# Products of the identity in TensorE's pauses of a two-layer graph attention kernel

### What does this kernel compute?

```python
h = jnp.maximum(_layernorm(x, axis=-1), 0.0)
# in each layer:
fs = (x @ Ws + bs).reshape(-1, H, D)
fd = (x @ Wd + bd).reshape(-1, H, D)
e = jax.nn.leaky_relu(fs[src] + fd[dst], 0.2)
logits = jnp.einsum('ehd,hd->eh', e, attn)
m = jax.ops.segment_max(logits, dst, num_segments=N)
ex = jnp.exp(logits - m[dst])
denom = jax.ops.segment_sum(ex, dst, num_segments=N)
alpha = ex / denom[dst]
out = jax.ops.segment_sum(alpha[:, :, None] * fs[src], dst, num_segments=N)
return jax.nn.elu(out)
```

### What does the change do?

Sixteen products of the identity with itself (128x128, float32), written into PSUM bank 4, stand ahead of TensorE's first transposes. Twenty-eight more stand in each of the two layers' segment stages, between the clears of banks 0, 1 and 3 and the transposes of L1393; the clear of bank 4 moves behind those transposes. Nothing reads what they write: the next use of the bank starts its sum anew.

```diff
+            def keep_running(b, count):
+
+                for _ in range(count):
+                    mm(ps[:, b, 0:P], ident[:, :], ident[:, :], start=True, stop=True)
+
             te.wait_ge(consts_ready, 2)
+            keep_running(4, 16)
             transposes(0, 0)
             project(0, 0)
...
-                for b in (0, 1, 3, 4):
+                for b in (0, 1, 3):
                     clear(b)
+                keep_running(4, 28)
                 te.wait_ge(wT_ready, l + 1)
                 for h in range(H):
                     last = nc.tensor.transpose(ps[:, 5, h * QT:(h + 1) * QT], cb["mT"][0:QT, h, :], ident[0:QT, 0:QT])
                 last.then_inc(w_mm, 1)
-                for b in (2, 6, 7):
+                for b in (2, 4, 6, 7):
                     clear(b)
                 te.wait_ge(w_ready, l + 1)
                 clear(5)
```

### What did one profiled run look like?

One profiled execution on the slowest core, in us unless ns is written; L12 is line 12 of the kernel. 1 busy time (PEld: TensorE's weight loads), 2 busy tenths in 40 slices (PEclk: granted clock), 3 DMA queues, 4 the chain that ended last, 5 costly groups with the idle time before them and its releaser, 6 DMA issues.

```text
span 1233.2 us, 15005 instructions
## 1 busy us (share of the span) xinstructions
PE 1023.2 (83%) x4289; PEld 667.7 (54%) x4290; DVE 997.8 (81%) x1505; ACT 561.2 (46%) x1525; POOL 674.8 (55%) x552
## 2 busy tenths in 40 slices
PE   6996688888888888886994998599998998998970
PEld 4553556666555555553884554244444444446860
DVE  6753899999999999998886844699999999993238
ACT  2000477777777777775004000266555556660012
POOL 1276488888888888881000020377777777740014
PEclk9998699999999999998997999699999999998995
DMA  7224377777667767751005032388888888860001
GB/s 265 104 58 157 111 206 197 196 200 197 196 191 195 201 197 196 200 183 77 1 0 198 33 104 103 129 261 266 264 266 261 260 267 265 265 195 34 0 26 63
DMA packets 46661, 203.05 MB, mean 165 GB/s; under 512 B 9190, under 2 KB 9816, under 8 KB 46376
## 3 DMA queue, kind: packets, MB, share of 16 engines
q0 software_dynamic: 35776, 170.96, 46.6%
q1 hardware_dynamic: 10856, 31.73, 7.0%
HBM read 190.43 MB, written 12.23 MB: 164 GB/s over the span
## 4 chain that ended last, share of the span: by engine, by line
PE 42%; DVE 29%; issue 18%; ACT 6%; DMA 2%; POOL 1%; DVEq 1%; ACTq 0%; SPq 0%; POOLq 0%
PE ps L1194 13%; DVE z L909 13%; PE ps L1326 11%; PE ps L1285 10%; DVE z L957 7%; PE ps L1295 5%; ACT gring L593 3%; DVE lgt L927 1%; DVE lgt L931 1%; ACT dlt L589 1%; PE ps L1329 1%; POOL gring L497 1%; DMA gring<-fs_table,srcq 1%; DVE gmax L934 1%; DMA fring<-fd_table,dstrow 1%
## 5 line engine op out<-in xcount | busy, mean ns | idle before, releaser
L497 POOL DMA_INDIRECT gring<-fs_table,srcq x344 | 431.8, 1255 | 302.2 <-DMA fs_table<-vres 163.0
L1285 PE MATMUL ps<-gring,ident 128*128 128x388 f32 x1376 | 499.7, 502 | 87.7 <-POOL gring L525 36.8
L1285 PEld LDWEIGHTS ps<-gring,ident 128*128 128x128 f32 x1376 | 249.2, 191 | 297.9 <-POOL gring L525 61.7
L585 ACT ACTIVATE gring<-gring 128x96 f32<-128x96 f32 x1032 | 278.8, 360 | 1.4
L909 DVE TENSOR_TENSOR z<-gring,ps 128x1540 f32<-128x1540 f32 x86 | 151.1, 1756 | 29.4 <-PE ps L1295 29.4
L909 DVE TENSOR_TENSOR z<-gring,fring 128x1552 f32<-128x1552 f32 x86 | 153.5, 1785 | 17.0 <-DMA fring<-fd_table,dstrow 11.7
L962 DVE SCALAR_TENSOR_TENSOR z<-z,a 128x770 f32<-128x770 f32 x172 | 158.5, 959 | 1.5
L957 DVE SCALAR_TENSOR_TENSOR z<-z,a 128x1536 f32<-128x1536 f32 x86 | 152.3, 1771 | 2.9
L1326 PE MATMUL ps<-vres,gring 128*128 x564 | 146.7, 401 | 4.0 <-DVE gring L1061 3.5
L502 POOL DMA_INDIRECT fring<-fd_table,dstrow x86 | 110.3, 1282 | 71.2 <-DMA fd_table<-vres 29.0
L593 ACT ACTIVATE gring<-gring,dlt 128x776 f32<-128x776 f32 x172 | 147.9, 930 | 1.4
(11 more groups left out here) (215 smaller groups left out, 832.5 us busy)
## 6 DMA issues: line engine op xcount, KB each, us to landing
gring<-fs_table,srcq POOLq DMA_INDIRECT x344, 4.7
fs_table<-vres SPq DMA_DIRECT2D x10, 388.0 KB, 2.4
fd_table<-vres SPq DMA_DIRECT2D x10, 388.0 KB, 2.5
gring<-in_L_gnn_W1s_dram SPq DMA_DIRECT2D x1, 2304.0 KB, 10.2
vres<-in_L_gnn_W1d_dram SPq DMA_DIRECT2D x1, 2304.0 KB, 18.2
gring<-in_L_gnn_Wos_dram SPq DMA_DIRECT2D x1, 2304.0 KB, 11.9
vres<-in_L_gnn_Wod_dram SPq DMA_DIRECT2D x1, 2304.0 KB, 17.3
h_saved<-vres SPq DMA_DIRECT2D x1, 1920.0 KB, 8.9
```

What stands on the lines that cost most here:

```text
L497: po.indirect_dma_start(gring[:, u, j, :], None, fs_table[l], bass.IndirectOffsetOnAxis(ap=srcq[:, t, j:j + 1], axis=0))\
L585: last = nc.scalar.activation(part, part, ACT.Copy, scale=gring[:, u, j, D + h:D + h + 1])
L1285: last = mm(ps[:, 2 * u + hf, 0:HALF], ident[:, :], gring[:, u, j, hf * HALF:(hf + 1) * HALF], start=(at == 0), stop=(at == G - 1), skip_g ...
```

### How long did it take before?

| what | measured |
|---|---|
| median time of three runs | 1234.88 us |
| time of the profiled execution | 1234.92 us |
| its span | 1233.2 us |
| TensorE busy | 1023.2 us (83% of the span) |
| VectorE busy | 997.8 us (81%) |
| ScalarE busy | 561.2 us (46%) |
| share of TensorE in the chain that ended last | 42% |
| a projection's 24 products, by the chain at 46.58 us | 7.98 us |
| six 128x128 transposes, by the chain at 44.96 us | 0.68 us |
| granted TensorE clock from 576.5 to 583.4, and from 583.4 to 590.0 us | 0.71 and 0.52 |
| granted TensorE clock from 1113 to 1118, and from 1118 to 1124 us | 1.00 and 0.56 |
| ScalarE's last save (L601) before the second segment stage's clears, by the chain | 1114.18 us, 0.39 us long |

### Faster or slower?

The kernel now needs 0.55% more time.

The changed kernel took 1242.49 us (median of six runs, 1241.48 to 1246.65); the kernel before took 1235.36 us in its six runs. The ratio is 1.0055, with a 95% interval from 1.0030 to 1.0081: slower by about 7.1 us. The spans of the two profiled executions are 1239.7 and 1233.2 us, 6.5 us apart, so the two traces hold nearly all of it. Three of 25 further executions of the kernel before took 1243.72 to 1244.06 us, at a mean granted clock of 0.938 to 0.939; the changed kernel's six ran at 0.947 to 0.950, as most of the kernel before's did, so its extra time isn't that.

A forecast was written before the change was run, and what follows sets the result against it. TensorE was taken to set the end at all three places, at its lower clock after pauses. Start -1.9, first segment stage -0.9 and second +2.2 sum to -0.6 us, giving 1234.0 us, range 1230 to 1238.

The forecast's parts named there:

- That the second stage's products would delay the first item: Second layer's segment stage: 28 dummy products ahead of the transpose add 3.4 us less the moved clear of 0.26.
- part of the second stage's loss to the clock: Second layer's first items: of some 2.6 us lost to the lower clock, 0.9 come back; stage net +2.2 us.
- The first stage, -0.9 us counted: First layer's segment stage: 28 dummies fit into the 5.13 us wait, first items and transposes run faster; -0.9 us.
- The start, -1.9 us counted: Kernel start: sixteen dummies delay nothing; 3.8 us to win on first projection and transposes, half counted for remaining pauses, -1.9.
- The sum: All three places together: -0.6 us, loops between unaffected; changed alignment of later low-clock stretches can add or take a microsecond.
- The strongest way to the slower side: All three places: clock falls again in every remaining pause, nothing is won, second stage's delay is left; 1238 us.

### Why was the prediction wrong?

The prediction was 1234.0 us, in a range from 1230 to 1238; the kernel took 1242.49, outside it and on the slower side. The main cause of the slowdown is the 28 products in the second layer's segment stage. They stand in front of the transpose that VectorE waits for, took 6.45 us there, and moved that transpose from 1115.66 to 1121.80 us and the first item from 1120.37 to 1126.52. With them alone added the kernel took 1242.96 us, with them alone taken out 1235.07, and the kernel before took 1235.73 beside these. Moved behind the transpose, in the same number, they left it at 1236.75.

- **That the second stage's products would delay the first item: right; by how much: wrong, and this is the step that failed.** It took 28 products at 0.113 to 0.136 us, 3.4 us, from rows of transposes and partial sums, as if a call were one instruction. A float32 product of the identity is two instructions: 56 for 28 calls, 0.115 us each (6.45 divided by 56), 6.45 us. Less the clear that moved (0.26 us) that is 6.2 us where 3.1 had been counted, and from the clears to the first item it measured 6.24 us more (11.90 against 5.66). The trace of before could have told: a projection's 12 products in the program are a row of x24, an item's three are x6, while the six transposes are x6. The prediction also took the transpose's input to be long ready; ScalarE had it done at 1115.43 us, 0.23 us before the transpose, which changes the sum little. The Trainium skill, in "FP8 and Floating Point Precision", section "TensorE Precision Notes", counts four passes for a true float32 product; the trace agrees in total, since two instructions of 0.115 us at 2.4 GHz are 276 cycles each for 128 columns, about two per column, four for the product.

- **That part of the second stage's loss to the clock (0.9 us of some 2.6) would come back: wrong.** Behind the products the wait for VectorE was still 3.28 us (3.49 before). The granted clock was 0.50 from 1126.5 to 1132 us, and the second item took 2.91 us, where it had taken 2.63: another 0.33 us lost. With the products behind the transpose no wait was left, and both items ran at full rate (1.56 and 1.54 us), but the first started 7.81 us behind the transpose and not 4.71, which used that gain up. The Trainium skill, in "TensorE: Matmul & The Clock Gate", section "HAM oscillation — how this bites in real kernels", describes bursts that each start cold because a wait lies between them. This stage agrees: the products stood ahead of the transpose, where there was no pause to fill, the wait behind it stayed empty, and the clock fell in that one. In the first stage the wait left was 1.07 us, and the clock held.

- **The first stage, -0.9 us counted: near (-0.8), in part by luck.** The 56 instructions didn't fit into the 5.13 us wait; they ended 1.0 us late (transposes at 584.43 instead of 583.45). But with the clock at 1.00 the eight transposes took 0.69 us instead of 1.08, and the first item 1.55 instead of 2.92, so the second item started 0.80 us earlier. The delay was left out of the prediction and the clock's gain counted too low, and the two misses nearly cancel.

- **The start, -1.9 us counted: wrong, +0.2 by the second projection.** Here too there were 32 instructions and not 16. They took 5.45 us and just ended when the transposes were due. The full gain came (10.95 to 8.01 us for the first projection, 1.51 to 0.82 for the transposes) and was lost right behind: TensorE stood for 2.18 us behind the histogram, from 25.32 to 27.50 us, in front of a product that waits for nothing in the program, and the granted clock then was 0.50 until 33.3. In the kernel before, it came there only at 28.68, too late to meet this. The load of the second weight matrix (2304 KB) was issued at 9.69 us and took 17.7 us to land, so it ended near 27.4; in one execution with that load held back until the histogram was done, the standstill was gone, and the next product started at 25.85. The step that failed was that everything behind the first projection is in series with it alone.

- **The sum.** -0.8 from the first stage, which had shrunk to -0.09 by the second stage's clears (why stays open), +6.24 of delay and +0.33 of clock give +6.5, against 6.5 between the spans. The strongest way to the slower side had been named as this stage's delay with nothing won, but at 1238 us; with the delay at its measured size of 6.24 it comes to 1241. Whether the early products and the first stage's gain anything isn't settled: the kernel with these two groups alone took 1235.07 us, ratio 0.9980 to the kernel before, interval 0.9956 to 1.0004.

### What carries over to other kernels?

Work that only keeps TensorE's clock up delays a hand-over to another engine by as much as doesn't fit into the wait ahead of it: 1.0 us where that wait was 5.13 us, 6.2 us where there was none. If it is added at all, it belongs behind the last instruction that the other engine waits for, and has to reach close to TensorE's next real work: with 3.28 us left empty the clock fell, with 1.07 us or nothing it held. Even so it gained nothing in this kernel: 1236.75 us with the products behind the transpose, 1235.07 with none in that stage. Count the instructions in the trace, not the calls: here a float32 product is two and a transpose is one. Size and place such work for each layer or trip by its own rows: in the first layer the wait ahead of the transposes was 5.13 us long, in the second there was none.

### What did the runs show of the hardware?

- **TensorE stood still until a large load was nearly in, with no wait in the program.** In three kernels with the early products and the weight load at its usual place, the histogram began at 21.13, 21.39 and 22.32 us, TensorE stood for 2.18, 2.27 and 0.86 us behind it, and the next product started at 27.50, 27.85 and 27.41: the end of the standstill hardly moves with its begin. It isn't exactly the load's end either: by issue and landing time the load was in at 27.4, 27.8 and 27.8 us, in the third case 0.4 us after TensorE had gone on. In the one execution with the load held back the next product started at 25.85. The wait is booked as "issue", with no releaser, and in the changed kernel the first of the product's two weight loads had already been done at 25.25 us. The Trainium skill, in "Runtime: NRT & Kernel Launch", section "Instruction fetch mechanics", says that a sequencer streams its instructions in blocks by a DMA queue of its own and that this is mostly hidden. A refill queued behind the load (the share of the DMA engines was at 1.02 from 20 to 25.3 us) would fit the times, but the trace doesn't bear it out: it records packets of two instruction queues, and in the changed kernel none of them starts between 11.03 and 36.11 us. What the load held up stays open.

- **The granted clock isn't recorded from the start.** In the kernel before it reads 1.00 from 11.5 to 21.2 us, while six transposes took 1.51 us (0.82 with the early products ahead of them) and the first projection 10.95 us (8.01). In the first microseconds the durations tell the clock, the record doesn't.

- **The clock's rise comes at different times from run to run.** The 32 early instructions took 5.45, 5.80, 6.14 and 6.73 us in four kernels that start alike, and in the last the first transposes came at 12.60 us instead of 11.32 (11.18 in the kernel before): work meant to hide in a pause can itself overrun it by over a microsecond.
